# Expert blocks of the second layer as pairs of 256-row halves, weights split on chip as they arrive

## The chip, the cores and the metric

One NeuronCore of a Trainium2 chip (trn2) runs the whole program. The metric is device time in microseconds, the median of several executions. The engines are TensorE (PE, with its weight loads shown apart as PEld), VectorE (DVE), ScalarE (ACT), GpSimd (POOL) and SyncE (SP), which here only issues DMAs. Each engine executes its own instructions in program order and waits on semaphores.

## The reference

Two layers work on `x` of 8 batches of 512 tokens, 128 wide, in float32. In short:

```python
for L in (0, 1):
    xn = layernorm(x)
    s = attention_L(xn)              # L0: windows of 10 and 20 tokens, then a gelu FFN
    g = silu(moe_L(xn))              # 8 experts, top 2
    x = x + s * g                    # L1: 16 heads over 512 tokens, rotary-like embedding

# moe_1: every token goes to 2 of 8 experts, hidden width 352
h1 = xr @ w1[e]                      # 128 -> 352
h3 = xr @ w3[e]
y[t] = sum over its 2 experts of gate * ((silu(h1) * h3) @ w2[e])    # 352 -> 128
```

## The kernel before

**Routing into blocks.** Each layer's router picks two experts per token (8192 assignments). Rows are sent to a DRAM buffer sorted by expert (`XS0D`, `XS1D`), by 64 indirect DMAs of 128 rows on POOL's queue ("send"). Each expert's rows are padded to blocks of `BLK` = 512, which for any routing fit in `NBLK` = 23 blocks; a block has one expert, read from the table `EB`. Outputs go to `Y0D` and `Y1D`, and are gathered back by indirect DMAs ("get", "get1").

**Orders written out.** `plan0` (first layer) and `plan1` (second layer) put every item of work at a time slot; every engine walks the same list, sorted by slot plus a shift of its own for each kind of item (the tables `MOVED` and `MOVED1`). What an engine does is thus in the order of its own sorted list. Items an engine has no part in have no effect on it.

**First layer.** Eight batches of window attention repeat every 9 slots: products of q and k (`products`, "qk", L458), summed over the head by PE (L726), DVE adds the bias (L1515) and takes the maximum ("window" 10 and 11, L1489), subtraction ("less", L465), ACT's exponential, sum (L1494), normalising ("even", L471), a spread of the weights by 11 DMAs ("window" 14, `WS<-WD`), products with the values ("mul0", "mul1", L479). For batches 0 and 1 DVE makes the products and subtractions (`EARLY` = 2), later ones are POOL's. "window" 4 is PE's QKV projection (L712) with ACT's eviction (L1001), "tail" 0 to 7 are projection, up projection and FFN. Beside them run 31 expert passes ("pair", "gate", "clip", "silu", "act", "down_e"), 8 for the shared expert and 23 for the blocks. Pass k of a block needs "sorted" k: PE transposes its rows (L681) and ACT evicts them to `XST`. Block j's loads are issued by SyncE two passes ahead, and the first waits for all 64 sends.

**The weights of the second layer.** PE multiplies in fp32r, which keeps part of a float32's mantissa, so each f32 operand is split in a high part (an fp32r copy) and a rest, and three products are added. The eight experts' `w1` and `w3` are split once, in the first layer, by eight items "split": SyncE loads both matrices of an expert into `STAGE`, ACT copies them to `SPH` (high), POOL subtracts them into `SPL` (low), SyncE stores both to the DRAM tensor `W1SD` and loads the next expert's. All four are in program order with their engines' other work.

**Second layer.** Attention over 16 units of a half batch each; "max" (PE L856, DVE L1742) finds row maxima, "scores" (PE L894, ACT exponential) and "pv" (PE L876) follow. At slot `BLOCKS_AT`, about half way, all expert blocks run in one piece (`blocks_plan`), then attention goes on. Per block PE transposes 512 rows ("xs", L681), ACT and DVE split them (`XRH`, `XRL`), and for each of three chunks of the hidden width (128, 128, 96) PE multiplies six times with 512 columns, three for `h1` and three for `h3`:

```python
out = PS[0:m, 2 * (q % 2) + which, :]
for n, (w, x) in enumerate(((which, XRH), (which, XRL), (2 + which, XRH))):
    ins = pe.matmul(out, WH[:, j % 2, w, f:f + m], x[:, j % 2, :], start=n == 0, stop=n == 2)
```

ACT takes a tanh ("h1" on ACT, `TH1`), DVE makes two products (`prod`, L1664 and L1668) into `A4`, and two chunks later PE adds the down projection in plain f32 (L936), which shows as two records per matmul. h1 of chunk q waits for the products of chunk q−2. ACT evicts the block's output (`YE1`), SyncE stores it. Loads into `WH` ("up"), of down weights ("w2") and of rows ("rows") are double-buffered. ("hilo" and "mag" prepare later attention batches: their four to five POOL operations of 2.4 to 4.5 us lie around the last sends.)

## Time and profile before

| | us |
|---|---|
| median of 3 runs (lowest, highest) | 1331.19 (1329.06, 1334.73) |
| profiled execution, own time | 1334.98 |
| its span, first to last instruction | 1333.2 |

| engine | busy us | share of the span |
|---|---|---|
| PE | 951.7 | 71% |
| DVE | 861.0 | 65% |
| ACT | 696.5 | 52% |
| POOL | 574.2 | 43% |

The mean granted TensorE clock is 0.859 of 2.4 GHz. Roughly: the first layer up to 467 us, attention to 908, expert blocks to 1080, the rest of attention and the combination to the end. The rows cited below are of this one profiled execution, and times in them count from the first instruction. A bracket at the end of a timeline row is the idle time of its engine before it and what ended it.

### The profile page before, as it was taken

The page shows a single profiled execution, that of the slowest core. Times are in us where ns is not written, and L with a number is a line of the kernel's source. Part 1 is how long each engine was busy: PE and PEld are TensorE (multiplying, and loading weights), DVE is VectorE, ACT ScalarE, POOL GpSimd, SP SyncE. Part 2 cuts the span into 40 slices and gives each one's busy share as a digit, 9 for nine tenths or more (in the row PEclk, how much of TensorE's full clock was granted, in tenths as well). Part 3 has the DMA queues.
Part 4 walks back from the last instruction along what each step waited for, and adds up shares of the span by engine and source line. Part 5 has one row for each costly group of instructions (what it writes and reads, how often), then busy time and mean ns, then how long its engine had stood idle before and what let it go on. Part 6 is the DMA issues. An engine that isn't in the chain of part 4 may idle for free.

```text
span 1333.2 us, 16144 instructions
## 1 busy us (share of the span) xinstructions
PE 951.7 (71%) x5318; PEld 511.4 (38%) x5318; DVE 861.0 (65%) x1348; ACT 696.5 (52%) x1039; POOL 574.2 (43%) x580
## 2 busy tenths in 40 slices
PE   5481467777777723477778777778999987778774
PEld 5230324444444412132322222226888852323221
DVE  6591676765655546886677765745666666866851
ACT  3240245555445422566765767674344357667674
POOL 6367546777685065053620566650000025706220
PEclk7786598888988955687778799999999999898998
DMA  7714436555556119134213352635665634544400
GB/s 245 269 44 134 131 105 161 144 147 143 154 133 168 60 32 115 34 56 65 38 28 48 44 106 46 114 95 132 204 199 193 204 74 75 93 60 65 74 21 13
DMA packets 86482, 142.12 MB, mean 107 GB/s; under 512 B 14973, under 2 KB 43774, under 8 KB 86398
## 3 DMA queue, kind: packets, MB, share of 16 engines
q1 hardware_dynamic: 77726, 123.50, 38.2%
q0 software_dynamic: 8192, 16.79, 5.5%
q10 hardware_dynamic: 480, 0.79, 0.5%
q8 instruction: 43, 0.70, 0.2%
q14 instruction: 41, 0.34, 0.1%
HBM read 58.17 MB, written 40.37 MB: 74 GB/s over the span
## 4 chain that ended last, share of the span: by engine, by line
PE 31%; ACT 12%; DVE 9%; issue 5%; DMA 4%; POOL 3%; SPq 2%; ACTq 0%; DVEq 0%; POOLq 0%
PE PS L917 7%; ACT P L984 7%; PE PS L876 6%; PE PS L894 5%; PE PS L936 5%; PE PS L856 3%; DVE MX L1742 3%; SPq L497 2%; POOL A L1315 2%; PE PS L842 2%; PE PS L681 2%; DMA KS<-MAG 1%; ACT MAG L984 1%; DVE XNT L1479 1%; PE PS L676 1%
## 5 line engine op out<-in xcount | busy, mean ns | idle before, releaser
L1742 DVE TENSOR_REDUCE MX<-PS 128x2 f32<-128x1024 f32 x256 | 307.8, 1223 | 124.0 <-PE PS L856 116.7
L984 ACT ACTIVATE P<-PS 128x1024 f32<-128x1024 f32 x256 | 262.0, 1023 | 148.3 <-PE PS L894 143.4
L894 PE MATMUL PS<-QS,KS 64*128 64x512 f32 x512 | 133.1, 516 | 87.0 <-ACT P L984 84.7
L1315 POOL DMA_INDIRECT A<-Y1D,POS x64 | 61.7, 964 | 270.9 <-DMA Y1D<-YE 186.2
L876 PE MATMUL PS<-P,V 128*32 128x512 f32 x1024 | 158.3, 694 | 0.1
L856 PE MATMUL PS<-KS,QS 62*128 62x512 f32 x512 | 130.1, 506 | 39.1 <-DVE MX L1742 28.8
L894 PEld LDWEIGHTS PS<-QS,KS 64*128 64x128 f32 x512 | 52.9, 202 | 210.2 <-ACT P L984 163.9
L917 PE MATMUL PS<-XRH,WH 128*128 128x512 f32 (+1 forms) x276 | 103.8, 417 | 0.5 <-DVE A L1668 0.5
L856 PEld LDWEIGHTS PS<-KS,QS 62*128 62x128 f32 x512 | 54.6, 210 | 120.6 <-DVE MX L1742 64.7
L775 PE MATMUL PS<-XST,WB 128*128 128x512 f32 x184 | 96.0, 647 | 2.4 <-DVE UL L1553 2.4
L1278 POOL DMA_INDIRECT XS0D<-XN,POS x64 | 64.6, 1009 | 43.7 <-issue 43.4
L1334 POOL DMA_INDIRECT XS1D<-XN,POS x64 | 61.7, 964 | 45.7 <-DVE MX L1742 35.7
L984 ACT ACTIVATE TH<-PS 128x512 f32<-128x512 f32 (+1 forms) x69 | 41.2, 598 | 76.2 <-PE PS L917 76.1
L1315 POOL DMA_INDIRECT YG<-Y0D,POS x64 | 62.8, 982 | 39.7 <-issue 37.1
L936 PEld LDWEIGHTS PS<-W,A 128*128 128x128 f32 (+1 forms) x552 | 71.9, 191 | 6.5
L936 PE MATMUL PS<-W,A 128*128 128x128 f32 (+1 forms) x552 | 72.4, 274 | 0.0
L1664 DVE SCALAR_TENSOR_TENSOR SL<-TH,PS 128x512 f32<-128x512 f32 (+1 forms) x69 | 47.1, 683 | 37.2 <-ACT TH L984 37.2
L458 POOL TENSOR_TENSOR G<-QKV 128x400 f32<-128x400 f32 (+2 forms) x54 | 54.4, 1035 | 32.3 <-issue 20.9
L984 ACT ACT_TABLE_LOAD x52 | 66.7, 1283 | 1.6 <-PEq L1848 0.7
L479 POOL TENSOR_TENSOR WS<-WS,QKV 128x400 f32<-128x400 f32 (+2 forms) x54 | 63.2, 1171 | 9.3 <-DMA WS<-WD 5.1
L1344 POOL TENSOR_TENSOR MAG<-MAG,EH 128x1024 f32<-128x1024 f32 x12 | 28.4, 2365 | 86.6 <-ACT MAG L984 86.1
L726 PE MATMUL PS<-G,HEADSUM 128*32 128x400 f32 x176 | 24.6, 588 | 53.0 <-DVE G L458 33.6
(222 smaller groups left out, 1817.5 us busy)
## 6 DMA issues: line engine op xcount, KB each, us to landing
WH<-W1SD SPq DMA_DIRECT2D x23, 704.0 KB, 4.6
WS<-WD SPq DMA_DIRECT2D x64, 200.0 KB, 4.2
QS<-EH SPq DMA_DIRECT2D x64, 128.0 KB, 4.2
KS<-EH SPq DMA_DIRECT2D x60, 128.0 KB, 6.1
WB<-in_wb SPq DMA_DIRECT2D x23, 322.0 KB, 2.9
XS<-XS0D SPq DMA_DIRECT2D x23, 256.0 KB, 4.0
Y0D<-YE SPq DMA_DIRECT2D x23, 256.0 KB, 4.3
XS<-XS1D SPq DMA_DIRECT2D x23, 256.0 KB, 3.8
```

What stands on the lines that cost most here:

```text
L479: eng.tensor_tensor(t, t, bc(v, [128, hi - lo, k, k], 2), ALU.mult))
L775: ins = pe.matmul(PS[:, 2 * pair + m, :], w[:, at:at + 128], x, start=True, stop=True)
L856: signal(pe.matmul(PS[:, s % 4, :], QS[rows, u % 3, hp, 128 * t:128 * t + 128], KS[rows, u % 3, hp, :], start=True, stop=True), "ms")
L876: ins = pe.matmul(PS[32 * a:32 * a + 32, 6, :], V[:, u // 2 % 2, k, at:at + 32], P[:, m % 2, a, :], start=k == 0, stop=k == NT - 1)
L894: signal(pe.matmul(PS[:, 4 + s % 2, :], KS[rows, u % 3, hp, 128 * k:128 * k + 128], QS[rows, u % 3, hp, :], start=True, stop=True), "st")
L917: ins = pe.matmul(out, WH[:, j % 2, w, f:f + m], x[:, j % 2, :], start=n == 0, stop=n == 2)
L936: ins = pe.matmul(PS[:, 4 + j % 2, 128 * t:128 * t + 128], A4[0:m, q % 3, 128 * t:128 * t + 128], W2[0:m, j % 2, c, :], start=c == 0 and t ...
L984: act.activation(*a, **k).then_inc(sem[name], 1)
L1278: pool.indirect_dma_start(XS0D, bass.IndirectOffsetOnAxis(POS[0][:, k, g:g + 1], 0), XN[:, g, :], None).then_inc(sem["sent"], 16)
L1315: pool.indirect_dma_start(dst[:, k, t, :], None, src, bass.IndirectOffsetOnAxis(pos[:, k, g:g + 1], 0)).then_inc(sem[name], 16)
L1334: pool.indirect_dma_start(XS1D, bass.IndirectOffsetOnAxis(POS[1][:, k, g:g + 1], 0), XN[:, g, :], None).then_inc(sem["sent1"], 16)
L1742: go("mx", dve.tensor_reduce(MX[:, u % 2, t].rearrange("p (o h) -> p o h", o=2)[:, :, hp], PS[:, s % 4 - 1:s % 4 + 1, :], AX.X, ALU.max))
```

## The change

1. In the second layer a block of 512 rows becomes a pair of two halves of `SUB` = 256 rows, each with an expert of its own. `NSUB` = 40 halves, `PAIRS` = 20 pairs. The second layer's routing works with 256 and bigger tables.
2. The eight "split" items of the first layer go, with `STAGE`, `SPH`, `SPL` and `W1SD`. SyncE loads the unsplit `w1` and `w3` of each half's expert, joined by the host into one tensor `w13`, into `RAW` (which lies in `XN`, hence a wait for the last send). ACT writes the high part and POOL the low part straight into the weight buffers (items "hi"). Those for pair 0 stand at slot `BLOCKS_AT` − 2, those for pair j+1 behind chunks 0 and 1 of pair j. The odd pairs' buffer lies under the attention's `P`.
3. Scores and their values are clamped to their side of the blocks.
4. `MOVED` and `MOVED1` are set anew. Most old entries concern items which the engine concerned ignores. Of what the engines do: POOL's order in the first layer is the same but for "split", SyncE's too but for "split" and a store moved ahead of the spreading loads. On PE, "window" 4 (QKV) and "tail" 1 of a batch now stand ahead of "sorted", where they stood behind it, "window" 6 (the first head sums) ahead of "sorted" and the second half of "pair". On ACT "sorted" stands behind "tail" 2 and "window" 4. In the second layer POOL's last send stands ahead of "mag" 5, and a few items move by one to seven places.

```diff
+SUB = 256
+NSUB = -(-((2 * B * T + E * (SUB - 1)) // SUB) // 2) * 2
+PAIRS = NSUB // 2
+PARTS = PAIRS * NCH
...
-        put(period * b + 9, ("split", b))
...
-        put(BLOCKS_AT - 9, ("up", j), ("w2", j))
+        put(BLOCKS_AT - 6, ("up", j), ("w2", j))
+        put(BLOCKS_AT - 2, ("hi", 0, j))
...
             out += [("h1", q), ("h3", q), ("prod", q)]
-            if c == NCH - 1 and j + 2 < NBLK:
-                out.append(("up", j + 2))
+            if c < 2 and j + 1 < PAIRS:
+                out.append(("hi", j + 1, c))
+            if c == NCH - 1 and j + 3 < PAIRS:
+                out.append(("up", j + 3))
...
-            def split(e):
-                sp.wait_ge(sem["split_lo"], e + 1)
-                load(W1SD[e, :, 0:2 * FF], SPH[:].rearrange("p s f -> p (s f)").bitcast(F32), "split_out")
-                load(W1SD[e, :, 2 * FF:4 * FF], SPL[:].rearrange("p s f -> p (s f)").bitcast(F32), "split_out")
-                if e + 1 < E:
-                    load(STAGE[:, 0], A["w1"][e + 1], "staged")
-                    load(STAGE[:, 1], A["w3"][e + 1], "staged")
...
             def up_weights(j):
                 if j == 0:
                     sp.wait_ge(sem["gw1"], 2)
-                e = sp.value_load(EB[1][0:1, j:j + 1], min_val=0, max_val=E - 1)
-                if j >= 2:
-                    sp.wait_ge(sem["hid3"], NCH * (j - 1))
-                load(WH[:, j % 2].rearrange("p s f -> p (s f)").bitcast(F32),
-                     W1SD[bass.ds(e, 1)].rearrange("o p f -> p (o f)"), f"wh{j % 2}")
+                    sp.wait_ge(sem["sent1"], 16 * 2 * TILES)
+                for h in range(2):
+                    e = sp.value_load(EB[1][0:1, 2 * j + h:2 * j + h + 1], min_val=0, max_val=E - 1)
+                    if j >= 2:
+                        sp.wait_ge(sem["split_lo"], 2 * (j - 2) + h + 1)
+                    load(RAW[:, j % 2, h], A["w13"][bass.ds(e, 1)].rearrange("o p f -> p (o f)"), f"raw{j % 2}")
...
                     if c == 0:
-                        pe.wait_ge(sem[f"wh{j % 2}"], 16 * (j // 2 + 1))
+                        pe.wait_ge(sem["split_lo"], 2 * (j + 1))
                         pe.wait_ge(sem["one_free"], SHARED["xs", j] + 1)
-                out = PS[0:m, 2 * (q % 2) + which, :]
-                for n, (w, x) in enumerate(((which, XRH), (which, XRL), (2 + which, XRH))):
-                    ins = pe.matmul(out, WH[:, j % 2, w, f:f + m], x[:, j % 2, :], start=n == 0, stop=n == 2)
+                for h in range(2):
+                    at = slice(SUB * h, SUB * h + SUB)
+                    out = PS[0:m, 2 * (q % 2) + which, at]
+                    for n, (w, x) in enumerate(((which, XRH), (which, XRL), (2 + which, XRH))):
+                        ins = pe.matmul(out, WHS[j % 2][:, h, w, f:f + m], x[:, j % 2, at], start=n == 0, stop=n == 2)
...
-            def split(e):
-                act.wait_ge(sem["staged"], 32 * (e + 1))
-                if e:
-                    act.wait_ge(sem["split_out"], 32 * e)
-                go("split_hi", SPH[:], STAGE[:], ACT.Copy)
...
+            def split(j, h):
+                act.wait_ge(sem[f"raw{j % 2}"], 32 * (j // 2 + 1))
+                if j == 1 and h == 0:
+                    act.wait_ge(sem["pv"], BEFORE["scores"] // 2)
+                if j >= 2:
+                    act.wait_ge(sem["hid3"], NCH * (j - 1))
+                go("split_hi", WHS[j % 2][:, h, 0:2].rearrange("p s f -> p (s f)"), RAW[:, j % 2, h], ACT.Copy)
...
-                elif what == "split":
-                    pool.wait_ge(sem["split_hi"], a[0] + 1)
-                    go("split_lo", pool.tensor_tensor(SPL[:], STAGE[:], SPH[:].bitcast(F32), ALU.subtract))
...
+                elif what == "hi":
+                    j, h = a
+                    pool.wait_ge(sem["split_hi"], 2 * j + h + 1)
+                    hi, lo = (WHS[j % 2][:, h, s:s + 2].rearrange("p s f -> p (s f)") for s in (0, 2))
+                    go("split_lo", pool.tensor_tensor(lo, RAW[:, j % 2, h], hi.bitcast(F32), ALU.subtract))
```

## Rows read from the trace of the kernel before

**Rows 1.** Page, busy time of each engine over the span
```profile
PE 951.7 (71%) x5318; PEld 511.4 (38%) x5318; DVE 861.0 (65%) x1348; ACT 696.5 (52%) x1039; POOL 574.2 (43%) x580
```

**Rows 2.** The chain that ended last: start us, us, what
```profile
988.74 1.39 PE PS L917 x6
...
996.04 1.40 PE PS L917 x6
...
1077.22 2.69 PE PS L936 x24
```

**Rows 3.** Timeline of PE at the block stage's entry: start us, us, engine, line
```profile
908.05 0.63 PE L681 MATMUL PS<-IDENT,XS 128*128 128x128 f32 x4 [2.78 <-DMA XS<-XS1D]
...
911.10 0.78 PE L917 MATMUL PS<-XRH,WH 128*128 128x512 f32 x1
```

**Rows 4.** Busy us and instructions of each engine, PEclk, DMA share, GB/s, one stretch
```profile
918.00:1077.00 159.00, 159.00 (x1001) 138.60 (x1001) 103.54 (x152) 63.79 (x109) 0.00 (x0) 1.00 0.58 188
```

**Rows 5.** PE timeline, then groups by form (busy us, mean ns)
```profile
918.16 0.39 PE L917 MATMUL PS<-XRL,WH 128*128 128x512 f32 x1
...
919.09 0.39 PE L917 MATMUL PS<-XRH,WH 128*128 128x512 f32 x1
...
292.82 1.88 PE L775 MATMUL PS<-XST,WB 128*128 128x512 f32 x4
...
L936 PE MATMUL PS<-W,A 128*128 128x128 f32 x344 | 45.3, 274 | 0.0
...
L936 PEld LDWEIGHTS PS<-W,A 128*128 128x128 f32 x344 | 45.0, 191 | 4.3
...
L917 PEld LDWEIGHTS PS<-XRH,WH 128*128 128x128 f32 x175 | 33.0, 189 | 5.5
```

**Rows 6.** The weight split's instructions: ns min/median/max, first and last start
```profile
L984 ACT ACTIVATE SPH<-STAGE x8: 780/790/792, 79.9 to 391.2; 128x704 fp32r<-128x704 f32 x8
...
L1296 POOL TENSOR_TENSOR SPL<-STAGE,SPH x8: 1674/1681/1885, 117.0 to 398.9; 128x704 fp32r<-128x704 f32 x8
```

**Rows 7.** Timelines of DVE and of SyncE's queue around the first split
```profile
91.05 1.48 DVE L471 TENSOR_TENSOR WD<-WD,WM 128x400 f32<-128x400 f32 x2
...
120.99 11.50 SPq L497 DMA_DIRECT2D WS<-WD  x11
...
132.41 0.57 DVE L479 TENSOR_TENSOR WS<-WS,QKV 128x400 f32<-128x400 f32 x1 [28.90 <-DMA WS<-WD]
```

**Rows 8.** Timelines of POOL, SyncE and PE around the last send
```profile
154.46 1.13 POOL L1278 DMA_INDIRECT XS0D<-XN,POS  x1 [0.30 <-issue]
...
167.87 3.33 POOL L458 TENSOR_TENSOR G<-QKV 128x400 f32<-128x400 f32 x4 [10.58 <-issue]
...
156.87 0.34 SPq L497 DMA_DIRECT2D XS<-XS0D  x1
...
159.64 1.09 PE L681 MATMUL PS<-IDENT,XS 128*128 128x128 f32 x4 [6.30 <-DMA XS<-XS0D]
...
166.28 3.39 PE L775 MATMUL PS<-XNT,WS 128*128 128x512 f32 x4
```

**Rows 9.** Timelines of POOL and PE in the repeating batches
```profile
291.34 3.51 POOL L458 TENSOR_TENSOR G<-QKV 128x400 f32<-128x400 f32 x4 [1.97 <-issue]
...
338.42 2.96 POOL L458 TENSOR_TENSOR G<-QKV 128x400 f32<-128x400 f32 x3 [3.36 <-PE PS L726]
...
370.87 3.32 POOL L458 TENSOR_TENSOR G<-QKV 128x400 f32<-128x400 f32 x4 [1.98 <-issue]
...
285.80 1.16 PE L676 MATMUL PS<-UPW,PPT 65*128 65x128 f32 x8 [1.05 <-ACT XST L984]
```

**Rows 10.** Timelines of POOL and DVE, one stretch of layer 0
```profile
297.85 2.96 POOL L458 TENSOR_TENSOR G<-QKV 128x400 f32<-128x400 f32 x3 [1.56 <-PE PS L726]
...
299.18 1.40 DVE L1553 SCALAR_TENSOR_TENSOR UL<-PS,WB,H 128x512 f32<-128x512 f32 x2
...
301.01 1.49 DVE L1563 TENSOR_SCALAR UL<-UL 128x512 f32<-128x512 f32 x1
```

More of the change, by code:

```diff
@@ new lines @@
+MOVED = {'POOL': {('tail', 2): 1.4, 'mul0': 0.6, ('qk', 2): 0.3, ('less', 0): 0.2, 'mul1': -1.0, ('even', 0): 0.5, ('qk', 0): 0.6, ('qk', 1): -0.5}, 'DVE': {('even', 1): 0.4, ('tail', 1): 1.0, 'yev': 0.4, ('window', 11): 0.4, ('window', 20): -0.5, 'act': 0.5, ('window', 10): -0.5, 'mul0': 1.5, ('qk', 0): 1.2, ('tail', 3): 0.3, ('less', 1): -1.0, 'mul1': -0.2, ('window', 9): -0.4, ('qk', 2): 0.3}, 'PE': {'down_e': 1.7, ('tail', 6): -1.0, ('window', 10): 0.5, ('tail', 7): -0.5, ('window', 8): 1.1, 'sorted': -1.8, ('tail', 1): -0.5, ('tail', 0): -1.0, ('window', 6): 0.7, ('pair', 0): -0.9, ('tail', 5): -0.3, ('pair', 1): 0.3}, 'ACT': {('tail', 6): -1.1, ('tail', 2): -1.1, ('window', 3): 0.8, 'sorted': -1.3, ('window', 12): 0.6, 'silu': 1.0, ('gate', 0): -0.8, ('tail', 5): -0.8, ('window', 4): 0.7, ('gate', 1): -0.1}, 'plan': {'period': 9, 'step': 3, 'start': 1}, 'SP': {('window', 14): 3.4, ('pair', 0): 2.3, 'yev': 4.5}}
@@ L192, in plan1 @@
             kind = item[0] + "_first" if item[0] != "max" and f < BLOCKS_AT else item[0]
-            timed.append((f + i / 64 + moved.get(kind, 0), item))
+            at = f + i / 64 + moved.get(kind, 0)
+            if item[0] in ("scores", "pv"):
+                u, i = divmod(item[1], 8) if item[0] == "pv" else (item[1], item[2] // 2)
+                early = LEAD + 2 * (8 * u + i) + 1 < BLOCKS_AT
+                at = min(at, BLOCKS_AT - 0.01 + 0.001 * (item[0] == "pv")) if early else max(at, BLOCKS_AT)
+            timed.append((at, item))
     timed += [(BLOCKS_AT - 0.005, item) for item in blocks_plan()]
@@ L198, in blocks_plan @@
 def blocks_plan():
-    out = [("xs", 0), ("xrl", 0), ("rows", 2), ("xs", 1), ("xrl", 1), ("rows", 3)]
+    out = [("xs", 0), ("xrl", 0), ("rows", 2), ("xs", 1), ("xrl", 1), ("rows", 3), ("up", 2)]
     for q in range(PARTS + 2):
@@ L310, in build @@
         CNT = sb("CNT", [128, 4, E])
-        CMP = sb("CMP", [128, E, E])
-        EBC = sb("EBC", [1, NBLK, E])
-        EBS = sb("EBS", [1, NBLK])
-        EB = [sb(f"EB{n}", [1, NBLK], I32) for n in range(2)]
+        CMP = sb("CMP", [128, E, MAXSUB])
+        EBC = sb("EBC", [1, NSUB, E])
+        EBS = sb("EBS", [1, NSUB])
+        EB = [sb(f"EB{n}", [1, (NBLK, NSUB)[n]], I32) for n in range(2)]
         POS = [sb(f"POS{n}", [128, 2, TILES], I32) for n in range(2)]
@@ L382, in build @@
         EH = sb1("EH", [128, 4, T])
+        with ExitStack() as stretch:
+            WHP = sb1("WHP", [128, 2, 4, FF], F32R, stretch)
         P = sb1("P", [128, 2, 4, T])
@@ L590, in _ @@
                     load(blocks(Y0D)[j], YE[:, j % 2], f"sto{j % 2}")
-                elif what == "split":
-                    split(*a)
             layer0_over(sp)
@@ L657, in _ @@
                     sp.wait_ge(sem["y1ev"], j + 1)
-                    load(blocks(Y1D)[j], YE1[:, j % 2], f"sto1_{j % 2}")
+                    load(pairs(Y1D)[j], halves(YE1[:, j % 2]), f"sto1_{j % 2}")
                 elif what == "mix1":
@@ L936, in down1 @@
                     ins = pe.matmul(PS[:, 4 + j % 2, 128 * t:128 * t + 128], A4[0:m, q % 3, 128 * t:128 * t + 128],
-                                    W2[0:m, j % 2, c, :], start=c == 0 and t == 0,
+                                    w2_of(j, t // 2)[0:m, c, :], start=c == 0 and t == 0,
                                     stop=c == NCH - 1 and t == NT - 1, skip_group_check=True)
@@ L1220, in _ @@
                     gate(*a)
+                elif what == "hi":
+                    split(*a)
                 elif what == "xs":
@@ L1394, in route @@
             def route(L, RT, scale, part):
-                s2, s3 = [128, E, E], [128, TILES, E]
+                size, most, blocks_of = (SUB, MAXSUB, NSUB) if L else (BLK, E, NBLK)
+                first = (E + NBLK) * L
+                s2, s3 = [128, E, most], [128, TILES, E]
                 pre = ("", "1")[L]
```

85 lines of the change are left out of this document (43 added, 42 removed).

## The prediction

> **What bounds the kernel now.** I read the page, then the chain that ended last, then the stretches by stage, then single stretches of the timeline where the diff touches something. Over the whole span no engine is full: PE 71%, DVE 65% [rows 1]. So the change has to be priced stage by stage.
>
> The second-layer expert blocks run from 911 to 1080 us. The chain in this stage is PE and nothing else: one block's first chunk starts at 988.74, the next block's at 996.04, so a block takes 7.30 us, and the 23 blocks with their last down projection 167.9 us (911.1, [rows 3], to 1077.22 + 2.69, [rows 2]). From 918 to 1077 PE is busy all of 159.0 us at a granted clock of 1.00 (2.4 GHz), DVE 103.5 us, ACT 63.8 us, POOL nothing [rows 4]. At 7.30 us a block that is 4.75 us of DVE and 2.93 us of ACT.
>
> Inside a block, an fp32r matmul of 512 columns starts every 0.2325 us (918.16 to 919.09 is four of them) [rows 5]; 18 of them are 4.19 us. The other 3.11 us are down projection and transposes.
>
> The first layer holds something less visible. POOL issues 64 sends of rows, the last at 154.46. The first weight split sits in the middle of them: its POOL half runs at 117.0 [rows 6]. SyncE, whose plan has "split 0" ahead of the window-spreading loads of batch 0, can store the result only behind that, and issues the spreading loads at 120.99. Their data had been ready since about 92.5 (DVE's two L471 operations, 91.05 + 1.48). DVE stands still 28.90 us until 132.41 [rows 7]. After the sends another split holds the first sorted rows back [rows 8].
>
> From 215 us on the batches repeat. POOL starts one at 291.34 and the next but one at 370.87, so 39.8 us each, and is nearly full; its gaps are a wait of 1.97 us ahead of each batch's products, and one of 3.36 us behind the first product [rows 9].
>
> **The change, part by part.**
>
> *Fewer blocks.* 2·8·512 assignments padded to 256 per expert fit in 40 halves, 20 pairs of 512 rows, against 23 blocks. At an unchanged 7.30 us per pair this is 3 × 7.30 = 21.9 us.
>
> *Twice the matmuls, half as wide.* A pair issues 36 matmuls of 256 columns and 36 weight loads. The trace has no fp32r matmul of 256 columns. From below: a record of the 128-column f32 down projection starts every (2.69 − 0.274)/23 = 0.105 us, with a 0.191 us weight load each [rows 2, 5]; 36 × 0.105 = 3.78, a pair of 6.89, a stage of 137.9 us. From above: if matmuls can't start faster than a weight load takes, 0.189 us [rows 5], 6.80 a pair, 9.92, 198.3 us. Does width scale? Four f32 records of 512 columns take 1.88 us, tail of the last included, 0.47 each, and the 24 of 128 columns 0.112 each by the same count [rows 2, 5]: four times, so no fixed part is seen there. Half of 0.2325 is 0.116; I put 0.004 on for the doubled number of loads, 0.120. That is nearest to the narrow f32 row, which has the same alternation of loads and short matmuls. A pair is 3.11 + 36 × 0.120 = 7.43, the stage 148.6 us: −19.3 us.
>
> The rows show a weight load running under the matmul before it: were they in turn, 0.2325 us less the load of 0.189 would leave 0.04 for 512 columns [rows 5]. The Trainium skill ("TensorE: Matmul & The Clock Gate", Part 3, The mechanism) says that a weight load overlaps running matmuls only when the row groups differ, which these full-height ones do not; by that every pair would pay its loads in full. The measured 0.2325 us speaks against it, and it is rival A below.
>
> *Split inside the stage.* Each pair has two ACT copies of 704 columns, 0.79 us each, and two POOL subtractions, 1.68 us each [rows 6]. ACT goes to 2.93 + 1.58 = 4.51 of 7.43 us, POOL from nothing to 3.36. For pair j+1 they stand behind the tanh of chunks 0 and 1 of pair j; the second subtraction ends about 2.4 + 0.75 + 0.6 + 0.79 + 1.68 = 6.2 us into the pair, 1.2 us ahead of need. Without that cover the price is what it is late by, per pair. The tanh of the next chunk comes a whole chunk (2.4 us) later than the copy's start, so it isn't delayed. Cost 0.
>
> *DVE beside POOL.* In layer 0 a DVE `tensor_scalar` of 512 columns that reads only SBUF took 1.49 us while POOL worked (301.01), against 0.42 in others of its kind, but the two operations that read PSUM, begun at 299.18 while POOL was multiplying, took 0.70 each as always [rows 10]. All three DVE operations of a chunk or pair read PSUM. So 0; rival C otherwise. The Trainium skill ("SBUF — State Buffer", Who interferes with whom) has the lock between DVE and GpSimd bind a DVE `tensor_tensor` when both inputs are in SBUF; that agrees with these rows.
>
> *Loads.* Per pair 704 KB of raw weights in two loads instead of 704 KB of split ones in one, 384 KB of down weights instead of 192. They are asked for one pair or more ahead, and DMA engines are 58% busy in this stage [rows 4]. 0.
>
> *Entry of the stage.* The raw loads must wait for the last send. The new POOL order puts that send ahead of the four 2.4 us operations that now hold it, so this is early enough. Two ACT copies (1.58 us) go ahead of the last exponentials and one more value matmul group ahead of the transposes; PE idles there 2.78 us for the rows anyway [rows 3]. Pair 1's split may be half a microsecond late. With routing tables grown to 16 and 40 entries: +1.5 us (0 to +4).
>
> *Splits taken out of layer 0, start.* The spreading loads go out when the data is ready, 92.5. They took 11.4 us before DVE could go on (120.99 to 132.41), so DVE would resume at 104 and not 132.4. Most of that 28 us is not gained: the next thing in line is the sends. They end 1.7 us earlier (the split that runs between them), at 153.9. Before, the sorted rows' load left at 156.87 and the first pass over them started in PE's order ahead of the up projection and of QKV of batch 2; the second half of pass 7 began at 166.28 [rows 8]. In the new order both stand ahead of the sorted transposes and have been done long since. Rows land at 158.0 (the load leaves 1.3 us after the last send and takes 2.8 more, as before), transposes 1.1, so pass 7 goes on at 159 (−7). POOL, which began batch 2 at 167.87 after an idle 10.58 us, begins at 153.9. Head sums of its first product then follow at 165.4 instead of 174.4. DVE is full from there to 202, so the shift stays: −8.5 us (bounds: −1.7, the split's slot alone, and −14, POOL's whole advance).
>
> *Splits taken out, steady batches.* The POOL split stands where POOL waits for DVE's maximum anyway (it is followed by 1.90 us of idle in each batch): taking it away gives nothing. But the order changed: QKV of the next batch no longer stands behind the sorted transposes and their eviction. PE lost 1.05 us there in each batch waiting for that eviction [rows 9], and the four transposes' own time; together I estimate 1.5 of the 1.97 us that POOL waits, five batches (3 to 7): −7.5 us (bounds 0, and −15.7 with the second wait of 1.56, 3.36 and 3.29 us in three batches gone too).
>
> *Other order changes.* POOL's and SyncE's orders are otherwise the same; in the attention stage only a few items move by one to seven places (DVE's first sums later, ACT's scores ahead of two evictions). 0, ±4.
>
> **Sum.** −19.3 + 1.5 − 8.5 − 7.5 = −33.8 us. The profiled execution took 1334.98: 1301.2. The median of the runs is 3.8 us lower than the profiled one: 1297.4.
>
> **Rivals.** *A, slower: weight loads don't hide under 256 columns.* Price: one matmul every 0.189 us, stage 198.3, +30.4 us where I have −19.3; 1334.98 − 14.5 + 30.4 = 1350.9, less 3.8: 1347. It decides the sign from the spacing at which the stage eats the other gains: (167.9 + 14.5)/20 = 9.12 per pair, 0.167 us a matmul. Against it: 0.105 us with loads of 0.191. For it: fp32r has its own 9% over what f32 rows suggest.
>
> *B, the first layer gives almost nothing,* since what was behind the stall waits for something else. Only the 1.7 us of the split's slot: −19.3 + 1.5 − 1.7 = −19.5, 1315.5 less 3.8: 1312. For it: POOL's sends end almost when they did. Against: POOL idles 10.58 us after them.
>
> *C, POOL's split makes DVE the engine that ends a pair.* If all 3.36 us of it block DVE: 4.75 + 3.36 = 8.11 per pair, +0.68 × 20 = +13.6 on my sum: 1297.4 + 13.6 = 1311.
>
> *D, the change doesn't do what it says:* block count doesn't matter as PE isn't the limit there. With PE busy for 159.0 of 159.0 us [rows 4] I give it no chance.
>
> **Chances.** My forecast 0.70, B 0.17, C 0.07, A 0.06. The likeliest case alone: 1287 to 1308 (stage ±6, start and batches −8 to +9). The range takes in B and C with some of their spread: 1284 to 1317. 0.5% is 6.7 us, about what a measurement can tell. Faster by more 0.90, within 0.03, slower 0.07.
>
> **What would show it.** Stage 149 us between the first and last expert matmul, PE still full, 0.120 us spacing; POOL `WH` subtractions of 1.7 us inside it, DVE operations unchanged at 0.68. DVE's wait of 28.90 us for `WS` gone, POOL's first products right behind the last send, batches 37 us or less apart. I am wrong if PE waits in the stage for POOL's `split_lo`, if matmul spacing is over 0.13, or if the third batch still begins near 215 us.

## The result, and the profile after

The changed kernel took 1298.58 us (median of three runs, 1295.26 to 1300.42) against 1331.19 us before (1329.06 to 1334.73); the ratio is 0.972, 95% interval 0.9675 to 0.976. The forecast was 1297. The profiled execution took 1298.58 us with a span of 1296.4; before it was 1334.98 and 1333.2. So 36.4 us went, where the working had 33.8. Where they went, by landmarks that both profiles have:

| stretch | before | after | measured | forecast |
|---|---|---|---|---|
| start to POOL's first product of batch 3 | 215.46 | 207.34 | −8.1 | −8.5 |
| from there to the same of batch 7 | 155.41 | 148.24 | −7.2 | −7.5 |
| to the first gather of layer 0's outputs (`YG`) | 97.1 | 92.6 | −4.6 | 0 |
| to attention's first maximum (`MX`) | 54.7 | 55.3 | +0.6 | 0 |
| to SyncE's last four loads `QS<-M` ahead of the blocks | 354.5 | 349.2 | −5.3 | 0 ±4 |
| to the first expert matmul | 33.9 | 37.2 | +3.3 | +1.5 |
| to the end of the blocks' last down projection | 168.8 | 149.4 | −19.4 | −19.3 |
| the rest, with what lies outside the span | | | +4.2 | 0 |

**The stage.** The chain that ended last, of the kernel after: start us, us, what. Two first chunks of neighbouring pairs (twelve matmuls each), and the last down projection. They answer to [rows 2].

```profile
902.59 1.41 PE PS L924 x12
...
909.97 1.41 PE PS L924 x12
...
1036.58 2.69 PE PS L943 x24
```

A pair takes 7.38 us, where 7.43 was forecast. The stretch from 900 to 1035 us of the kernel after, by engine (busy us and count), then PEclk, DMA share, GB/s, as in [rows 4]:

```profile
900.00:1035.00 135.00, 135.00 (x1172) 135.00 (x1170) 86.91 (x129) 77.17 (x126) 61.21 (x36) 1.00 0.67 206
```

PE is full, ACT and POOL have the split on top, and DVE is at 64%. The spacing, from PE's timeline in that stage, and the group of its weight loads (busy us, mean ns), to be held against [rows 5]:

```profile
1030.47 0.27 PE L924 MATMUL PS<-XRL,WHP 128*128 128x256 f32 x1
1030.59 0.40 PE L924 MATMUL PS<-XRH,WHP 128*128 128x256 f32 x2
...
1031.67 0.28 PE L924 MATMUL PS<-XRH,WHP 128*128 128x256 f32 x1
1031.79 0.61 PE L943 MATMUL PS<-W,A 128*128 128x128 f32 x4
...
L924 PEld LDWEIGHTS PS<-XRH,WH 128*128 128x128 f32 x144 | 23.5, 189 | 0.0
```

Eleven matmuls start between 1030.47 and 1031.79: 0.120 us each, with a load of 0.189 us to each. The split and DVE's operations in the same stretch (ns min/median/max, first and last start):

```profile
L991 ACT ACTIVATE WHP<-XN x18: 781/782/783, 906.1 to 1026.7; 128x704 fp32r<-128x704 f32 x18
L1360 POOL TENSOR_TENSOR WHP<-XN,WHP x18: 1702/1712/1717, 907.1 to 1027.6; 128x704 fp32r<-128x704 f32 x18
...
L1680 DVE SCALAR_TENSOR_TENSOR SL<-TH,PS x55: 671/687/689, 901.2 to 1034.2; 128x512 f32<-128x512 f32 x37, 96x512 f32<-96x512 f32 x18
```

**The start of layer 0.** Timelines of SyncE's queue, DVE, PE and POOL in the kernel after; they answer to [rows 7, 8].

```profile
94.85 11.70 SPq L514 DMA_DIRECT2D WS<-WD  x11
...
157.15 0.34 SPq L514 DMA_DIRECT2D XS<-XS0D  x1
...
109.26 0.56 DVE L497 TENSOR_TENSOR WS<-WS,QKV 128x400 f32<-128x400 f32 x1
...
165.20 0.75 DVE L1569 SCALAR_TENSOR_TENSOR UL<-PS,WS,H 128x512 f32<-128x512 f32 x1 [28.62 <-ACT H L991]
...
159.88 1.09 PE L686 MATMUL PS<-IDENT,XS 128*128 128x128 f32 x4 [27.57 <-DMA XS<-XS0D]
160.75 3.62 PE L780 MATMUL PS<-XNT,WS 128*128 128x512 f32 x4
...
154.90 0.96 POOL L1287 DMA_INDIRECT XS0D<-XN,POS  x1 [0.30 <-issue]
155.88 3.31 POOL L476 TENSOR_TENSOR G<-QKV 128x400 f32<-128x400 f32 x4
...
198.79 0.88 POOL L483 TENSOR_TENSOR WD<-WD,WM 128x400 f32<-128x400 f32 x1 [10.44 <-DVE WM L1505]
```

DVE's wait of 28.90 us for the spread weights is gone, and one of 28.62 us stands 33 us later: now it waits for the second half of pass 7, which waits for the sends. The stall moved, and only what was done ahead of it counts. POOL starts batch 2 right behind its last send, 12 us earlier than before, and then stands 8.14 us for TensorE's head sums (until 168.74) and for DVE's maxima (10.44 us, and 7.27 at 186.49).

**The steady batches.** POOL's first product of batches 5, 6 and 7, kernel after, as in [rows 9]:

```profile
280.99 3.51 POOL L476 TENSOR_TENSOR G<-QKV 128x400 f32<-128x400 f32 x4 [1.55 <-issue]
...
318.22 3.69 POOL L476 TENSOR_TENSOR G<-QKV 128x400 f32<-128x400 f32 x4 [1.84 <-issue]
...
355.58 3.51 POOL L476 TENSOR_TENSOR G<-QKV 128x400 f32<-128x400 f32 x4 [1.56 <-issue]
```

They are 37.2 and 37.4 us apart (39.0 and 40.6 before). The wait ahead of the products shrank by 0.4 us only; it is the second wait, for TensorE's sums (3.36 us in [rows 9], 1.56 us in [rows 10]), that is wholly gone: in batch 7 the second group of products follows its predecessor with no idle time. What that wait hung on is shown below, with the first layer.

### The profile page after: what moved, and what is told of

Its sections match the earlier page's. It is cut to its first block, busy times and chain, and to the rows that moved or that the text cites. A ratio compares the mean times of both kernels' runs of the same rounds, so it can differ in the third digit from the quotient of the medians.

```text
span 1296.4 us, 16811 instructions
## 1 busy us (share of the span) xinstructions
PE 934.2 (72%) x5540; PEld 517.4 (40%) x5540; DVE 845.9 (65%) x1327; ACT 711.1 (55%) x1056; POOL 632.0 (49%) x612
## 3 DMA queue, kind: packets, MB, share of 16 engines
q1 hardware_dynamic: 81886, 113.69, 37.2%
q0 software_dynamic: 8192, 16.79, 5.4%
## 4 chain that ended last, share of the span: by engine, by line
PE 32%; ACT 12%; DVE 8%; issue 5%; DMA 3%; SPq 2%; POOL 2%; ACTq 0%; DVEq 0%; POOLq 0%
ACT P L991 7%; PE PS L881 6%; PE PS L924 6%; PE PS L899 6%; PE PS L943 4%; PE PS L861 3%; DMA KS<-MAG 2%; SPq L514 2%; DVE MX L1758 2%; PE PS L847 2%; PE PS L686 1%; PE PS L681 1%; ACT MAG L991 1%; PE PS L906 1%; ACT MAG L1096 1%
## 5 line engine op out<-in xcount | busy, mean ns | idle before, releaser
L780 PE MATMUL PS<-XST,WB 128*128 128x512 f32 x184 | 90.7, 617 | 2.7 <-issue 2.7
L991 ACT ACTIVATE TH<-PS 128x512 f32<-128x512 f32 (+1 forms) x60 | 35.8, 596 | 54.5 <-PE PS L924 54.3
L1680 DVE SCALAR_TENSOR_TENSOR SL<-TH,PS 128x512 f32<-128x512 f32 (+1 forms) x60 | 41.0, 683 | 34.5 <-ACT TH L991 34.5
L686 PE MATMUL PS<-IDENT,XS 128*128 128x128 f32 x172 | 29.0, 294 | 39.4 <-DMA XS<-XS0D 33.7
L1519 DVE TENSOR_REDUCE WO<-WS 128x130 f32<-128x1300 f32 (+1 forms) x16 | 36.6, 2287 | 29.5 <-POOL WS L497 29.4
L1360 POOL TENSOR_TENSOR WHP<-XN,WHP 128x704 fp32r<-128x704 f32 x20 | 34.2, 1709 | 43.8 <-ACT WHP L991 43.7
L1360 POOL TENSOR_TENSOR WH<-XN,WH 128x704 fp32r<-128x704 f32 x20 | 34.1, 1705 | 43.0 <-ACT WH L991 42.9
## 6 DMA issues: line engine op xcount, KB each, us to landing
XS<-XS0D SPq DMA_DIRECT2D x23, 256.0 KB, 4.1
Y0D<-YE SPq DMA_DIRECT2D x23, 256.0 KB, 4.3
XS<-XS1D SPq DMA_DIRECT2D x20, 256.0 KB, 4.2
```

Of the source, the lines that this page charges most:

```text
L780: ins = pe.matmul(PS[:, 2 * pair + m, :], w[:, at:at + 128], x, start=True, stop=True)
L991: act.activation(*a, **k).then_inc(sem[name], 1)
L1360: go("split_lo", pool.tensor_tensor(lo, RAW[:, j % 2, h], hi.bitcast(F32), ALU.subtract))
```

## The experiments

Each was timed beside the kernel before on the same chip. The figures compared are ratios to it and, in the profiles, the positions of the same landmarks.

**The changed kernel once more.**

> The changed kernel once more, beside which the others of this call are read. Theory: 32 to 37 us below the kernel before (1331), so 1295 to 1300; first expert matmul about 21 us earlier than before, a pair in 7.38 us. It also tells how far one kernel's stage times repeat.

1306.29 us, ratio 0.978 (0.976 to 0.98): 29.6 us below the kernel before, and above the 1295 to 1300 that were expected. Everything up to `MX` is within 0.5 us of the first profile and the stage is the same, 150.0 us from its first matmul to its last store. But the stretch from `MX` to the first expert matmul took 396.1 us instead of 386.4. Two rows by stretch, with PEclk the third number from the right: the first is of the first profile of the changed kernel, the second of this one, both from `MX` to a `QS<-M` load in the middle of this attention, the same in both:

```profile
503.00:715.50 212.50, 149.93 (x706) 60.44 (x704) 162.65 (x305) 129.72 (x169) 74.57 (x87) 0.77 0.32 49
```

```profile
503.00:725.00 222.00, 154.73 (x710) 61.28 (x710) 166.96 (x304) 129.79 (x170) 73.82 (x87) 0.75 0.30 47
```

The mean granted clock was 0.77 in one execution and 0.75 in the other; between the levels of 1.2 and 2.4 GHz that is 98 us at the lower one (0.46 × 212.5) against 111. Over the fourteen profiles the seven shortest of these stretches (212 to 218 us) had 0.75 to 0.79, the five longest (221 to 223) 0.71 to 0.75. So this attention varies by up to 10 us between executions of one kernel, in step with the clock it is granted, and the −5.3 us of the table above can't be credited to the change.

The fourteen profiles rather point the other way. From `MX` to the last `QS<-M` loads the four with 512-row blocks (the kernel before, and e5, e6 and e6b below) took 350.9 to 355.3 us, mean 353.4, at clocks of 0.82 to 0.85; the ten with pairs took 349.2 to 365.4, mean 358.2, at 0.79 to 0.84. The first profile of the changed kernel is the shortest of its ten. By the means this attention became 4.8 us longer, with a lower clock. Whether the change brings the lower clock about is not shown, and what decides the clock of an execution stays open.

**Three more pairs.**

```diff
-NSUB = -(-((2 * B * T + E * (SUB - 1)) // SUB) // 2) * 2
+NSUB = 46
```

> The changed kernel with 46 halves in 23 pairs instead of 40 in 20, all else the same; the six more halves are padding. Theory (the count of blocks is one term, at the price of a full pair): 3 x 7.38 = 22.1 us above the changed kernel, 1321. Rival (part of the block stage's shrinkage came from something else, or a pair's work lies under something): clearly less than 22, for example 10.

1331.53 us, ratio 0.9963 (0.9942 to 0.9985). The stage took 172.2 us against 150.0: 22.2 for three pairs, 7.4 each, as expected. The number of pairs is what pays in the stage: with 23 it takes 2.7 us longer than the 169.5 us of the 23 blocks (first matmul to last store in each). The kernel as a whole is then 0.4% faster than before, although its first `YG` comes at 448.5 as in the changed kernel: in its profile the stretch from `MX` to the first expert matmul took 402.6 us, the longest of all.

**Other widths.** 128 columns (e2), and 512 with one expert's weights for the whole pair (e3):

```diff
-                for h in range(2):
-                    at = slice(SUB * h, SUB * h + SUB)
+                for h, at in ((0, slice(0, 128)), (0, slice(128, 256)), (1, slice(256, 384)), (1, slice(384, 512))):
```

```diff
-                for h in range(2):
-                    at = slice(SUB * h, SUB * h + SUB)
+                for h, at in ((0, slice(0, 512)),):
```

> The changed kernel, with each half's matmuls cut once more, 72 of 128 columns a pair; same result. It looks for the width at which weight loads or anything else of fixed size begin to show. If cost is columns alone: 0.059 us each, pair 7.38, total 1298. If a weight load bounds it at the spacing of the narrow f32 rows, 0.105 us: 72 x 0.105 + 3.11 = 10.67 us a pair, 20 x 3.3 = 66 us more, 1364. If loads do not overlap at all, 0.189 each: 16.7 us a pair, 1485.

> The changed kernel, with the hidden matmuls of a pair again 18 of 512 columns, for which both halves use the weights of the first half's expert; so the second half is computed with a wrong expert. Theory (the halving costs 36 x 0.1186 less 18 x 0.2325, 0.085 us a pair): 1.7 us below the changed kernel. Rival A in a mild form (each of the additional 18 weight loads shows as 0.03 us or more): 10 us or more below.

e2 took 1374.94 us, ratio 1.029 (1.0225 to 1.0357), its stage 218.4 us, 68.4 longer. e3 took 1300.79 us, ratio 0.9733 (0.9712 to 0.9754), its stage 148.0 us, 2.0 shorter, where 1.7 was expected. (The rest of the 5.5 us between its median and 1306.29 is outside the stage; `MX` to the first expert matmul took 391.1 us in it, 396.1 in the changed kernel beside it.) e3 computes every second half with the other half's expert. Of e2's three expectations it is the middle one, a pace set by the weight loads, that came near: 1364 us. PE's timeline in e2, a chunk of 96 hidden columns and one of 128 behind it:

```profile
1029.79 0.25 PE L923 MATMUL PS<-XRH,WHP 128*96 128x128 f32 x1
1029.87 0.25 PE L923 MATMUL PS<-XRL,WHP 128*96 128x128 f32 x1
...
1030.21 0.25 PE L923 MATMUL PS<-XRH,WHP 128*96 128x128 f32 x1
...
1031.30 0.28 PE L923 MATMUL PS<-XRL,WH 128*128 128x128 f32 x1
...
1032.42 0.39 PE L923 MATMUL PS<-XRH,WH 128*128 128x128 f32 x2
```

With 128 weight columns a matmul starts every 0.112 us (ten between 1031.30 and 1032.42), with 96 every 0.084 us (five between 1029.79 and 1030.21): three quarters, in proportion to the weights and not to the 128 columns that stream. Here the loads set the pace. The Trainium skill ("TensorE: Matmul & The Clock Gate", LDWEIGHTS) states a load as the number of weight columns over 1.2 in ns, so 107 and 80 ns; the trace agrees to 5%.

48 matmuls of the one and 24 of the other make 7.39 us a pair against 36 × 0.120 = 4.32, 61 us in 20 pairs; beside the rest of the 68.4 stands a mean clock of 0.96 over that stage, where the changed kernel has 0.99. In the changed kernel a chunk of 96 takes as long as one of 128, 1.41 to 1.44 us for twelve, and e3 starts a matmul of 512 columns every 0.23 us:

```profile
1001.83 0.39 PE L923 MATMUL PS<-XRL,WH 128*96 128x512 f32 x1
...
1002.99 0.27 PE L942 MATMUL PS<-W,A 128*128 128x128 f32 x1
```

(five in 1.16 us). So at 256 columns, streaming still sets the pace, 0.120, but the load of 0.112 is just below it: half the width is nearly free. A quarter costs 61 us in 20 pairs, while no padding at all would save four pairs of 7.38 us (8192 rows are 16 times 512), 29.5 us.

**A split that does almost nothing.**

```diff
+                n = 2 * FF if j < 2 else 8
-                go("split_hi", ..., RAW[:, j % 2, h], ACT.Copy)
+                go("split_hi", ...[:, 0:n], RAW[:, j % 2, h, 0:n], ACT.Copy)
```

(the same `n` in POOL's subtraction; from the third pair on most weights are left over from earlier pairs)

> The changed kernel, in which from the third pair on ACT and POOL split only 8 of the 704 columns of a half, so the weights of those pairs are mostly left over from pairs 0 and 1. Semaphores and loads stay. Theory (the split lies wholly beside PE): pair still 7.38 us, total within 1 us of the changed kernel. Rival C (POOL's reads hold DVE up, or ACT's copies delay a tanh): pair nearer 7.1, 3 to 6 us below.

1306.87 us, ratio 0.9777 (0.9746 to 0.9809) against 0.978; the stage took 150.0 us, as with the whole split. Rival C is refuted: the 61 us of POOL work beside DVE cost the stage nothing. DVE's operations in the stage read PSUM and kept their 0.69 us.

**The first layer, taken apart.** Four kernels take the two edits of layer 0 apart. e5 is the kernel before with each split nine slots later, so that none stands ahead of batch 0's spreading loads but each of batches 3 to 7 still has one at its old place. e6 is the kernel before with the new `MOVED` (the splits' shifts kept), e6b has both, e7 is the changed kernel with the old `MOVED`, and so has no splits in layer 0.

```diff
-        put(period * b + 9, ("split", b))
+        put(period * b + 18, ("split", b))
```

> The kernel before with one edit: the eight split items stand nine slots (one batch) later on every engine, so that the first one no longer sits between the sends of the first layer and ahead of batch 0's spreading loads. Order otherwise old, splits still there, 23 blocks. Theory of the prediction (the stall of 28.9 us is caused by it, but most of what it frees waits for the sends, and the gain of 8 us needs QKV of batch 2 ahead of the sorted transposes, which the old order has behind): DVE's wait gone, only 2 to 4 us below the kernel before, 1328. Rival (the stall itself is worth the 8 us whatever the order): 1323.

> The kernel before with the new order table of the first layer, with the split items where they were. Theory: batches 3 to 7 repeat 1 to 3 us faster each, in all 7 us, and 4 us at the end of the layer; the start is still stalled: 1320. Rival (the batches got faster since the splits left POOL and ACT, not by the order): no gain in the batches, 1331.

> The kernel before with both edits: new order of the first layer and splits one batch later; splits and 23 blocks are kept. Theory (first-layer gain is stall removed together with order): first gather about 448 to 451 us instead of 468, all 17 to 20 us, 1313. If the two are independent, it is the sum of the two single edits; if it is more, they need each other, as the prediction has it. If the splits' own time on POOL matters, it stays 3 us or more short of 448.

> The changed kernel with the first-layer order table of the kernel before (pairs of halves, their split in the second-layer stage, and the second-layer table stay new). Theory: the order table alone carries the first layer's gain at and after the sends, 14.2 us at the first YG gather when it was put into the kernel before; taking the split out frees the spreading loads only. So the first YG gather comes at 460 to 463 us (448.2 in the changed kernel, 462.4 in the kernel before with its splits later, 468.0 in the kernel before), the third batch's first product on POOL near 213 to 215, the stage of the blocks stays 149 to 150 us, the time is 12 to 14 us over that of the changed kernel: 1311 to 1318. Rival: taking the split away is what shortens the first layer and the table only matters beside the splits: YG at 450 and the time within 3 us of the changed kernel's.

A fifth, e10, takes one item of the new order back:

```diff
-            put(at - 1, ("sorted", k))
+            put(at - 2 if k >= 12 else at - 1, ("sorted", k))
```

> The changed kernel with one thing of the first layer's order undone: from pass 12 on, the sorted rows' transposes and their eviction stand one slot earlier again on TensorE and ScalarE, so that in each batch (4 and later) they are ahead of the next batch's QKV projection as in the kernel before; the order up to batch 3 is unchanged. Theory (the prediction's step): this order is what shortens the steady batches, 1.5 us each of POOL's wait and in some of them the second wait for TensorE's probabilities; so the third batch still begins at 207, batches 3 to 7 take 148.2 + 4 x 1.5 = 154 us or a little more (152 to 156), POOL waits about 2 us ahead of its products, and the time is 5 to 8 us over the changed kernel's. Rival: the runs with the old table and no split (151.3 us for batches 3 to 7) and with the new table and splits (150.8) show that half of the 7.2 us comes from the splits' absence and half from the table as a whole; this one item of the table is worth at most 1 us: batches 3 to 7 at 148 to 149.5 us, the time within 2 us.

| kernel | batch 3 starts | batches 3 to 7 | 7 to first `YG` | first `YG` | ratio |
|---|---|---|---|---|---|
| before | 215.5 | 155.4 | 97.1 | 468.0 | 1 |
| e5, splits later | 215.0 | 151.8 | 95.7 | 462.4 | 0.9971 (0.9942 to 1.0001) |
| e6, new order | 209.5 | 150.8 | 93.4 | 453.8 | 0.9934 (0.9905 to 0.9963) |
| e6b, both | 209.6 | 149.3 | 96.2 | 455.1 | 0.9915 (0.9885 to 0.9945) |
| e7, no splits, old order | 214.7 | 151.3 | 93.7 | 459.7 | 0.9881 (0.9855 to 0.9906) |
| changed kernel, once more | 206.9 | 148.2 | 93.1 | 448.2 | 0.978 (0.976 to 0.98) |
| e10, sorted rows first | 207.0 | 151.2 | 96.2 | 454.4 | 0.9795 (0.9749 to 0.9841) |

e7 came out as expected: 11.5 us later at `YG`, and its ratio is 0.0101, 13.5 us, over the changed kernel's. e6b did not: `YG` was expected at 448 to 451 and came at 455.1, no earlier than in e6, and their ratios don't tell the two apart. Three things follow.

*The start.* Freeing the spreading loads without the new order gains 0.5 to 0.7 us (e5, e7). DVE's timeline in e5, then in e6:

```profile
103.53 0.57 DVE L479 TENSOR_TENSOR WS<-WS,QKV 128x400 f32<-128x400 f32 x1 [0.27 <-DMA WS<-WD]
...
161.38 0.69 DVE L1532 TENSOR_TENSOR X<-PS,XN 128x512 f32<-128x512 f32 x1 [34.60 <-PE PS L676]
```

```profile
114.51 0.57 DVE L479 TENSOR_TENSOR WS<-WS,QKV 128x400 f32<-128x400 f32 x1 [5.84 <-DMA WS<-WD]
```

In e5 the stall is gone at 103.5 and back, longer, at the up projection, which PE has behind the sorted rows. e6 gains 5.9 us of the 8.1, but it is not the order alone: in it the spreading loads leave at 102.56 although the splits are there, and DVE waits 5.84 us for them and not 28.90. So most of the start can be had with the splits in place, as long as the order gets the loads out early and has QKV ahead of the sorted rows. The last 2.2 us go with the splits: two of them stand between e6's sends, and POOL begins batch 2 at 159.04 in it, at 155.88 without splits.

*The steady batches.* e6 gains 4.6 us of four intervals, e5 3.6, e7 4.1, both edits 7.2. As e5 still has a split in each interval, taking them out is worth 0.5 us with the old order (e7 against e5). What e5 and e7 lack is the second wait of batches 5 and 6 of the kernel before (1.56 and 3.36 us), and that wait goes with the granted clock. PE's QKV projection ahead of batch 6, and 7 us around it by engine (PEclk is the third number from the right), in the kernel before and in e5:

```profile
325.86 2.70 PE L712 MATMUL PS<-XIT,WQKV 64*32 64x130 f32 x48
...
326.00:333.00 7.00, 7.00 (x57) 4.36 (x52) 1.41 (x2) 4.12 (x16) 4.95 (x6) 0.51 0.54 112
```

```profile
324.39 1.60 PE L712 MATMUL PS<-XIT,WQKV 64*32 64x130 f32 x48
...
324.50:331.50 7.00, 7.00 (x70) 4.49 (x69) 3.56 (x5) 5.95 (x19) 4.95 (x6) 1.00 0.53 109
```

At 1.2 GHz the projection takes 2.70 us for 1.60, and the head sums start 7.05 us behind POOL's first product and not 3.76 (337.36 and 332.59): 3.3 us, the second wait. The three kernels with the old order (before, e5, e7) have fifteen batches 3 to 7. In four of them (5, 6 and 7 of the kernel before, 7 of e5) the mean clock in the 12 us around POOL's first product was 0.72 to 0.86, and these four have a second wait, of 1.54 to 3.36 us; in the other eleven it was 1.00, and there is none. This is read from traces; no edit sets the clock. No batch 3 to 7 of the eleven profiles with the new order, in which QKV mostly stands earlier, has that wait, though the clock around batch 4 of the repeated kernel was 0.86. So some 3.6 of the 7.2 us are a wait that this one profile of the kernel before has by its clock; how often its other executions have it is open.

*One item.* e10 loses 3.0 us in the batches and 3.1 to 3.6 between batch 7 and `YG`. POOL's first product of batches 4 and 5 in e10:

```profile
244.79 3.69 POOL L476 TENSOR_TENSOR G<-QKV 128x400 f32<-128x400 f32 x4 [2.50 <-issue]
...
282.69 3.69 POOL L476 TENSOR_TENSOR G<-QKV 128x400 f32<-128x400 f32 x4 [2.17 <-issue]
```

The wait ahead of them is 0.6 to 1.0 us longer, as the forecast's reason says, but at half the size; both the theory (1.5 us a batch) and its rival (at most 1 us in all) missed. With 151.2 us for the four intervals e10 is where e7 is, with the whole old order and no splits (151.3): in these batches that one item is what the order is worth once the splits are gone. That e10 also loses 3 us at the end of the layer had been in neither, and it is not what the old order costs there: e7 has 93.7 us in that stretch. In time e10 stands 1.5 thousandths over the changed kernel, which its interval does not resolve; the landmarks do.

**The old order of the second layer.**

```diff
-MOVED1 = (the new table)
+MOVED1 = (the table of the kernel before)
```

> The changed kernel with the second-layer order table of the kernel before. Theory: the new table costs 3 to 4 us behind the blocks (252.6, 251.7, 252.9 and 252.4 us from the last Y1D store to the end in four executions with the old table; 256.5, 253.8, 258.3, 256.0, 255.7 and 254.9 in six with the new one) and about as much between the first MX reduction and the blocks (388.4, 386.6, 389.3, 384.7 with the old one; 386.4, 396.1, 402.6, 391.1, 395.8, 395.5 with the new). So the store-to-end stretch is 252 to 253 us, the stretch ahead of the blocks 385 to 390, and the time 4 to 8 us below the changed kernel's: a ratio to the kernel before of 0.967 to 0.974. Rival: the difference is due to the new row layout (40 half blocks, their gathers and tables), not to the order: the stretches stay at 254 to 258 and 391 to 396 and the time within 2 us of the changed kernel's. Second rival: the old table puts the entry of the blocks later, as it was made for blocks without a split: the stage starts 3 us or more later.

1312.9 us, ratio 0.9834 (0.9808 to 0.9861): slower than with the new table, not faster. The theory fell: the stretch from the last `Y1D` store to the end stayed at 255.2 us. The second rival was right. SyncE's queue, POOL and PE at the entry of the blocks in e8:

```profile
876.09 1.49 SPq L514 DMA_DIRECT2D XN<-in_w  x2
...
884.68 2.57 SPq L514 DMA_DIRECT2D QS<-EH  x4
...
892.42 10.40 SPq L514 DMA_DIRECT2D XS<-XS1D  x4
...
872.81 1.00 POOL L1340 DMA_INDIRECT XS1D<-XN,POS  x1 [0.28 <-POOL MAG L1351]
...
898.58 1.09 PE L686 MATMUL PS<-IDENT,XS 128*128 128x128 f32 x4 [9.13 <-DMA XS<-XS1D]
```

The last send stands behind four "mag" operations and leaves at 872.81. SyncE waits for it to load the raw weights into `XN`, and the rows' loads are queued behind that wait: PE idles 9.13 us where it had 2.78 [rows 3]. From `QS<-M` to the first expert matmul it is 43.5 us, against 37.2 in the changed kernel and 33.9 before. e8 puts back the whole table, but the chain of these rows leads to the send alone: in the changed kernel it leaves at 856.37, ahead of the "mag" operations, and the transposes find their rows there.

**Filling the wait that is left.** Batch 1's spreading loads go ahead of pass 6's row load on SyncE, and DVE does batch 1's products and the trigonometric step inside its wait for the sends:

```diff
+    if engine == "SP":
+        ahead([("window", 1, 14)], ("pair", 6, 0))
+    if engine == "DVE":
+        products = [item for item in order if item[0] in ("mul0", "mul1") and item[1] == 1]
+        ahead([("trig",)] + products + [("window", 1, 19), ("window", 1, 20)], ("gate", 7, 1))
+    if engine == "ACT":
+        ahead([("trig",)], ("sorted", 8))
```

(`ahead` takes the items out of an engine's list and puts them in front of the one named)

> The changed kernel, with batch 1's window-spreading loads ahead of pass 6's row load in SyncE's order (that one waits for the end of the sends), and in VectorE's order batch 1's products, its two window sums and the trigonometric work ahead of the second gate product of pass 7, the instruction that waits 28.62 us for the sends; ScalarE's trigonometric step goes ahead of the sorted rows' first eviction. Theory: VectorE is what batch 2 waits for after the sends, so the 12.0 us of products and sums and 5.6 us of trigonometric work that stood at 173.6 to 194 us come off it: batch 3 starts on POOL 8 to 15 us earlier (192 to 199 instead of 207.3), the first YG gather at 434 to 441, the time 8 to 14 us below the changed kernel's. Rival: batch 2 hangs on POOL's own products (begun at 155.88) or on TensorE, and VectorE's work lay beside them: batch 3 comes at 205 or later and the time is within 3 us.

1294.93 us, ratio 0.9697 (0.9671 to 0.9724), against 0.978 (0.976 to 0.98) for the changed kernel measured again and 0.972 (0.9675 to 0.976) in its first timing: the fastest of all, 11 us below the repeated kernel by the ratios, with 8 to 14 expected. Batch 3 starts at 196.66, 10.7 us earlier, and the first `YG` comes 10.9 us earlier, at 437.3. DVE, then POOL, in e9:

```profile
143.21 2.03 DVE L512 TENSOR_TENSOR WS<-WS,QKV 128x400 f32<-128x400 f32 x4 [2.02 <-DMA WS<-WD]
...
150.02 4.47 DVE L1534 TENSOR_REDUCE WO<-WS 128x130 f32<-128x1300 f32 x2
167.03 0.75 DVE L1584 SCALAR_TENSOR_TENSOR UL<-PS,WS,H 128x512 f32<-128x512 f32 x1 [12.53 <-PE PS L795]
...
157.58 3.31 POOL L491 TENSOR_TENSOR G<-QKV 128x400 f32<-128x400 f32 x4
...
188.16 0.88 POOL L498 TENSOR_TENSOR WD<-WD,WM 128x400 f32<-128x400 f32 x1 [5.51 <-DVE WM L1520]
...
196.66 3.51 POOL L491 TENSOR_TENSOR G<-QKV 128x400 f32<-128x400 f32 x4 [1.55 <-issue]
```

DVE's wait is down from 28.62 to 12.53 us and POOL's for the maxima from 10.44 to 5.51. From batch 2's first product to batch 3's it is now 39.1 us (51.5 in the changed kernel), near the 37 of a steady batch; what is left ahead of it is the 64 sends themselves, the last of which leaves 1.7 us later than in the changed kernel (156.59). Batch 1's nine products took 5.1 us of DVE in the gap (2.03 + 3.04), beside POOL's sends; in the changed kernel, beside POOL's own products, they took 7.5. Their sums took 4.5 and 4.6 us. The moves of e9 were not tried apart.

## Why the prediction was right, and where it was not

*The stage* held: 0.120 us spacing, 7.38 us a pair for 7.43, −19.4 us for −19.3, PE full, the split hidden. (The forecast took 23 × 7.30 = 167.9 us for a stretch whose own two ends are 168.8 apart; its 148.6 was 0.8 too low likewise, which cancels.) Rival A is refuted by the spacing, C by e4, and e1 shows that the number of pairs carries it. The 0.120 has less room under it than the forecast thought. It read 0.105 us from the 24 narrow f32 matmuls, by dividing 2.69 us; that is the time since the chain's step before, and from their own start (1077.06) they take 2.84, 0.112 each. That is the pace of e2's loads, which the forecast took for the pace of their width: "four times, so no fixed part is seen" was the wrong reading. The 9% that it gave fp32r over the f32 rows is not in them either: half of 0.47 is 0.235, against 0.2325.

*DVE beside POOL* cost nothing, as forecast. The rows that the forecast reasoned from [rows 10] have no `tensor_tensor` with both inputs in SBUF. DVE's products in layer 0 are such operations, and beside POOL's they did stretch (5.1 to 7.5 us for nine, see e9); the stage has none.

*The entry* was +3.3 us for +1.5, inside its bounds. e8 bears out the step on the send: with the old table the entry costs 6.3 us more.

*The start of layer 0* was right in size and partly wrong in its path. Right: the stall for `WS` ends, POOL starts behind the last send, and the gain needs the new order, since without it the splits' going is worth 0.7 us (e7), close to rival B's 1.7. Wrong: the forecast put the gain down to the splits' removal, while 5.9 of the 8.1 us come by the new order with the splits still there (e6). The sends did not end 1.7 us earlier but at 154.90, 0.4 later, though the split is gone from between them. PE's second half of pass 7 went on at 160.75 for a forecast 159, and the head sums followed at 167.69 instead of 165.4.

*The steady batches* came out at −7.2 us for −7.5 (36.7 to 37.4 us apart, where 37 or less was forecast) by luck: two misses that cancel. The 1.5 us a batch for having QKV ahead of the sorted transposes were too many: 3.0 us in four intervals (e10), 0.75 each. (The −7.5 are of five batches; 6.0 of them belong to these four intervals, the rest to the stretch behind.) The other 4.1 are the splits' "taking it away gives nothing", which nearly held by itself (0.5 us, e7 against e5), and 3.6 from the second wait, which the forecast had at nothing in its sum and only in its bounds. Its 39.8 us a batch were the mean of intervals of 37.9 (twice), 39.0 and 40.6 us: it took for the steady pace what two waits at 1.2 GHz had added.

*Other changes* held ±4 us on paper and had more in them. Of the −4.6 us behind batch 7, 3.3 are the second wait of batch 7, which lies in this stretch of the kernel before; e7, with the old order, has 93.7 us there. The −5.3 us in attention are the execution's and not the change's, as shown above. And +3.8 us of span stand behind the blocks: four profiles of kernels with 512-row blocks have 251.7 to 252.9 us from the last store to the end, ten with pairs 253.6 to 258.3. It isn't the order (e8, 255.2), the width (e3, 256.0) or the split (e4, 255.7). Part of it goes with the clock: 0.92 in this stretch in all four with blocks, 0.89 to 0.91 in seven with pairs (254.9 to 258.3), the changed kernel's first profile among them. Three with pairs have 0.92 (the repeat, e9, e10), and 253.8, 255.4 and 253.6 us, so 1 to 3 us remain that are not explained; what remains of the change was not tried.

*The sum*, 1297.4 us against 1298.58, is closer than its terms: gains and losses of 3 to 5 us that the forecast did not have cancelled, and the same kernel took 1306.29 us when measured again. What repeats is the stage (−19.5 us) and the first layer up to `YG` (−19.8, where the forecast had −16.0).

## What to carry to other kernels

When a stall in one engine's order is taken away, look for the next wait in that same order before counting it: here 28.90 us became 28.62 us elsewhere, and the gain came from what the order lets run ahead of it. Before a gain of a few us is credited to an edit, look at the clock that TensorE was granted in that stretch, in both kernels and in a second profile of each: here the clock accounted for half of what the steady batches gained, and attention's gain went with it altogether. A wait that can't be shortened is a place to put work, if what feeds that work is not queued behind the same wait on another engine. Narrowing matmuls to save padding is nearly free as long as streaming a matmul's columns takes longer than loading its weights, and turns into a loss at the width where it doesn't: measure both spacings first.

## What the runs showed of the hardware

- fp32r matmuls with 128 weight columns start every 0.2325, 0.120 and 0.112 us at 512, 256 and 128 streamed columns, with 96 weight columns every 0.084 us at 128.
- A weight load of 128 columns that is recorded with 0.19 us costs 0.112 us of pace (e2): its record overlaps the next one's.
- The granted clock of one and the same stretch of attention was 0.71 to 0.79 in fourteen profiles of these kernels, and the stretch 212 to 223 us long.
- TensorE at 1.2 GHz around the products that another engine waits for showed there as a wait of 1.54 to 3.36 us, in four of fifteen batches; in the eleven at 2.4 GHz there was none.
- DVE products with both inputs in SBUF took 7.5 us beside POOL's products and 5.1 beside its sends; DVE operations that read PSUM kept 0.69 us beside POOL's subtractions.
